# State-space stage: state products in another PSUM bank, a reordered fill and turn, weights loaded in the stage ahead

**Profiler page.** The page is one execution under the profiler, slowest core; times in us unless marked ns, Lnnn a source line. Parts: engine busy times, 40 slices in busy tenths (PEclk is TensorE's granted clock), DMA queues, the critical chain, the costliest instruction groups (busy, mean ns, idle before and its releaser), DMA issues. The chain is left out here.

```text
span 2849.2 us, 57740 instructions
## 1 busy us (share of the span) xinstructions
PE 2360.0 (83%) x20480; PEld 1620.9 (57%) x20480; DVE 1628.3 (57%) x4136; ACT 1363.7 (48%) x2098; POOL 1131.1 (40%) x1163
## 2 busy tenths in 40 slices
PE   5955576666999889888989888998897779998977
PEld 3544465555666455555545555666566646666666
DVE  4666677776113467767767653431453457667754
ACT  3521122222332387877778773521112366676652
POOL 3419999960001267755765650000462011122110
PEclk9977778797999899999999999998898989998999
DMA  4454444531101021111112101000000000000001
GB/s 145 148 157 138 129 133 152 156 104 51 37 1 41 29 64 54 54 58 46 56 48 63 42 27 46 1 0 2 1 1 8 28 1 1 0 0 0 1 1 60
DMA packets 158411, 148.26 MB, mean 52 GB/s; under 512 B 21168, under 2 KB 141104, under 8 KB 155120
## 3 DMA queue, kind: packets, MB, share of 16 engines
q1 hardware_dynamic: 138432, 105.51, 12.4%
q0 software_dynamic: 3456, 23.07, 2.2%
q10 hardware_dynamic: 16304, 16.83, 2.0%
HBM read 100.51 MB, written 40.63 MB: 50 GB/s over the span
## 5 line engine op out<-in xcount | busy, mean ns | idle before, releaser
L1628 POOL TENSOR_SCALAR a_dist<-a_dist,a_mq 128x512 f32<-128x512 f32 x512 | 357.5, 719 | 143.6 <-ACT a_mq L1567 143.6
L1671 DVE TENSOR_SCALAR_CACHE_REDUCE a_dist<-a_ring 128x512 f32<-128x512 f32 x512 | 332.3, 686 | 93.7 <-PE a_ring L1316 92.3
L1557 ACT ACTIVATE a_pT<-a_psT 128x1024 f32<-128x1024 f32 x256 | 258.0, 1024 | 123.5 <-PE a_psT L1328 116.7
L1328 PE MATMUL a_psT<-ident,a_dist 128*128 128x128 f32 x2048 | 277.1, 284 | 17.6 <-ACT a_pT L1557 17.6
L1328 PEld LDWEIGHTS a_psT<-ident,a_dist 128*128 128x128 f32 x2048 | 245.1, 147 | 49.9 <-issue 20.6
L1551 ACT ACTIVATE a_dist<-a_dist 128x2048 f32<-128x2048 f32 x128 | 237.1, 1903 | 41.1 <-DVE a_dist L1671 38.2
L1316 PE MATMUL a_ring<-a_stack 102*128 102x512 bf16 x512 | 186.6, 400 | 68.4 <-DVE a_dist L1671 32.9
L1316 PEld LDWEIGHTS a_ring<-a_stack 102*128 102x128 bf16 x512 | 48.4, 98 | 235.3 <-DVE a_dist L1671 162.7
L997 POOL TENSOR_TENSOR c_y<-c_prod 128x1024 f32<-128x1024 f32 x16 | 37.2, 2350 | 335.8 <-DVE c_prod L1030 333.9
L3032 ACT ACTIVATE ds_wtm<-ds_wg,ds_par 128x256 f32<-128x256 f32 x64 | 29.0, 500 | 284.3 <-issue 230.3
L1341 PE MATMUL a_psO<-a_pT,a_va 128*32 128x512 f32 x1024 | 137.0, 612 | 2.3 <-ACT a_pT L1557 2.3
(11 more groups left out here) (404 smaller groups left out, 5525.7 us busy)
## 6 DMA issues: line engine op xcount, KB each, us to landing
a_stack<-a_parts_dram SPq DMA_DIRECT2D x384, 64.0 KB
a_parts_dram<-a_parts SPq DMA_DIRECT2D x32, 384.0 KB, 2.5
bf_w<-in_up_w_dram POOLq DMA_DIRECT2D x10, 1024.0 KB, 7.0
bf_w<-in_down_w_dram POOLq DMA_DIRECT2D x10, 1024.0 KB, 6.0
ds_nbg<-tok_nbk ACTq DMA_DIRECT2D x128, 64.0 KB
X<-in_x_dram SPq DMA_DIRECT2D x2, 2048.0 KB, 11.2
feat_v<-di_part SPq DMA_DIRECT2D x16, 256.0 KB, 2.6
tok_nbk<-di_nbk SPq DMA_DIRECT2D x16, 256.0 KB, 3.0
```

The lines of the kernel that those rows point to most:

```text
L1328: last = turn(psT[:, u % 2, kb, q * P:(q + 1) * P], dist[:, g % 2, i, q, k * P:(k + 1) * P], core.ident[:])
L1557: a(pT[:, u // 2, u % 2], psT[:, u % 2], ACT.Exp).then_inc(exp_done, 1)
L1628: last = nc.gpsimd.tensor_scalar(d, d, -1.0, mq[:, g % 2, i, q:q + 1], ALU.mult, ALU.add)
L1671: ts(dist[:, gg % 2, i, q, :], ps[:], 1e-12, 3.0e38, ALU.max, ALU.min, accum_out=mq[:, gg % 2, i, q:q + 1]).then_inc(ring_out, 1)
```

**Old kernel.**

| | before |
|---|---|
| time, median of 3 runs | 2849.76 us (2844.16 to 2850.66) |
| the profiled execution's own time | 2851.17 us |
| its span | 2849.2 us |
| mean granted TensorE clock | 0.911 of full speed |
| TensorE busy, whole span | 2360.0 us (83%) |
| VectorE busy | 1628.3 us (57%) |
| ScalarE busy | 1363.7 us (48%) |
| GpSimd busy | 1131.1 us (40%) |
| in 2500 to 2550 us of the span (inside the stage): TensorE, VectorE, ScalarE, GpSimd busy | 45.89, 37.65, 32.30, 9.15 us of 50 |
| the same stretch: granted TensorE clock | 0.93 |

**Computes.**

```python
zxbcdt = u @ W_in
z, xBC, dt = jnp.split(zxbcdt, [D_INNER, 2 * D_INNER + 2 * NGROUPS * D_STATE], axis=-1)
dt = jax.nn.softplus(dt + dt_bias)
A = -jnp.exp(A_log)
xpad = jnp.pad(xBC, ((0, 0), (D_CONV - 1, 0), (0, 0)))
xBC = sum((xpad[:, j:j + l, :] * conv_w[:, j] for j in range(D_CONV))) + conv_b
xBC = jax.nn.silu(xBC)
...
Y_diag = jnp.einsum('bcln,bcsn,bhcls,bcshp->bclhp', Cm, Bm, Lmat, X)
decay_states = jnp.exp(A_cs[..., -1:] - A_cs)
states = jnp.einsum('bcln,bhcl,bclhp->bchpn', Bm, decay_states, X)
...
Y_off = jnp.einsum('bcln,bchpn,bhcl->bclhp', Cm, states, out_decay)
```

**Change tried.**

- A new object `StateSpaceWeights` holds the eight weight tiles; SyncE loads them in the first mixture stage, one stage ahead.
- The products of the new state go to `psX` in place of `psO`, and the transposes of the next values into `psX` wait until that state is read.
- VectorE's order in a chunk is new: state, output, inputs of the chunk after next, output from the state, convolution. The convolution was ahead of the output.
- The product of the old state with its decay (`st2`) goes from VectorE to GpSimd.
- In the fill the step sizes (`dt`) are projected first, and their chain is put among the convolutions; ScalarE takes the gates (`z`) in turn with the activations.
- The hardware loop is gone: eight turns are written out. Waits that can't bind in turn 0 are left out.
- At the end of a turn `dt_decay` and `dt_sums` of the next turn follow the addition to X, where they were ahead of it.

```diff
-def mixture_stage(nc, core, mx, tag):
+def mixture_stage(nc, core, mx, tag, beside=None):
...
+        if beside is not None:
+            @block.sync
+            def _(sp):
+                beside.load(sp)
...
+class StateSpaceWeights:
+
+
+
+    def __init__(self, core, w_in, conv_w, conv_b, dt_bias, a_log, norm_w, w_out, upto):
...
+        self.loaded = core.sem("sw_loaded")
+        self.sources = (w_in, conv_w, conv_b, dt_bias, a_log, norm_w, w_out, upto)
+
+    def load(self, sp):
+        w_in, conv_w, conv_b, dt_bias, a_log, norm_w, w_out, upto = self.sources
+        for dst, src in ((self.win[:], w_in.rearrange("(k p) n -> p k n", p=P)),
+                         (self.wout[:], w_out.rearrange("(k p) n -> p k n", p=P)),
+                         (self.cw[:], conv_w), (self.cb[:], conv_b), (self.nw[:], norm_w),
+                         (self.dtb[:], dt_bias.unsqueeze(0).broadcast_to([P, HM])),
+                         (self.neg_a[:], a_log.unsqueeze(0).broadcast_to([P, HM])), (self.tri[:], upto)):
+            sp.dma_start(dst, src).then_inc(self.loaded, 16)
...
-        def batches(eng, front, back):
-
-
-            front(0)
-            with eng.Fori(0, B // 2 - 1) as b2:
-                for u in range(2):
-                    back(b2 * 2 + u, u, 2)
-            back(B - 2, 0, 1)
-            back(B - 1, 1, 0)
+        def batches(front, back):
+
+            front()
+            for b in range(B):
+                back(b, b % 2, min(2, B - 1 - b))
...
-            pe.wait_ge(loaded, 128)
-            pe.wait_ge(prep, 1 + KI)
...
-            def front(b):
+            def front():
                 for k in range(KD):
-                    turn_rows(b, k)
-                for p in range(NP_):
-                    project(b, 0, p)
-                project_dt(b)
-                sum_dt(b, 0)
+                    turn_rows(0, k)
+                pe.wait_ge(loaded, 128)
+                pe.wait_ge(xnT_done, KD)
+                project_dt(0)
+                for p in range(NCT):
+                    project(0, 0, p)
+                sum_dt(0, 0)
+                for p in range(NCT, NP_):
+                    project(0, 0, p)
...
-                    pe.wait_ge(xdt_done, at(TPB, c))
-                    if c == 0:
+                    if c >= 2:
+                        pe.wait_ge(st_done, at(TPB - 1, c - 1))
+                    elif c:
+                        pe.wait_ge(xdt_done, at(TPB, c))
+                    elif b:
                         pe.wait_ge(yT_done, at(TPB, 0))
...
                         chunk_inputs(c + 1)
                     if c:
                         pe.wait_ge(st_done, at(TPB - 1, c))
+                        if c >= 2:
+                            pe.wait_ge(yo_done, at(TPB - 1, c - 1))
                         nc.tensor.matmul(psO[:], xbc[:, KI + 1, q], st[:], start=True, stop=True).then_inc(yo_ps, 1)
-                    else:
-                        pe.wait_ge(yo_done, at(TPB - 1, 0))
                     if more and c:
                         project(b + 1, 1 - u, 2 + c)
                     if c + 1 < TPB:
                         pe.wait_ge(xdec_done, at(TPB - 1, c + 1))
-                        pe.wait_ge(yo_done, at(TPB - 1, c))
-                        nc.tensor.matmul(psO[:], b_tok[:, c % 2, :], xdec[:, c % 2, :],
+                        pe.wait_ge(xdt_done, at(TPB, c + 2))
+                        nc.tensor.matmul(psX[:], b_tok[:, c % 2, :], xdec[:, c % 2, :],
...
-            act.wait_ge(loaded, 128)
-            a(neg_a[:], neg_a[:], ACT.Exp).then_inc(a_exp, 1)
-            act.wait_ge(prep, 1 + KI)
...
+            def front():
+                normalise(0)
+                take_rows(0)
+                for p in range(3):
+                    take_projection(0, 0, p)
+                softplus(0, 0)
+                a(neg_a[:], neg_a[:], ACT.Exp).then_inc(a_exp, 1)
+                for p in range(3, NCT):
+                    take_projection(0, 0, p)
+                silu(0, 0, 0)
+                silu(0, 0, 1)
                 for p in range(NCT, NP_):
-                    take_projection(b, 0, p)
-                softplus(b, 0)
-                normalise(b + 1)
+                    take_projection(0, 0, p)
+                    silu(0, 0, 2 + p - NCT)
+                normalise(1)
...
+                    if 0 < c < TPB - 1:
+                        pool.wait_ge(st_done, at(TPB - 1, c))
+                        tt(heads(st2[:]), heads(st[:]), spread(dv[:, ETOT, c, :], [P, HM, PM], 2),
+                           ALU.mult).then_inc(st_step, 1)
...
+            def front():
+                dt_biased(0, 0)
                 for c in range(NCT):
-                    convolve(b, 0, c)
-                dt_biased(b, 0)
-                dt_decay(b, 0)
-                dt_sums(b, 0)
+                    convolve(0, 0, c)
+                    if c == 2:
+                        dt_decay(0, 0)
+                    if c == 3:
+                        dt_sums(0, 0)
...
+                def output_from_state(c):
+                    dve.wait_ge(yo_ps, at(TPB - 1, c))
+                    dve.wait_ge(dt_act, at(6, 6))
+                    tt(heads(yo[:]), heads(psO[:]), spread(dv[:, EOUT, c, :], [P, HM, PM], 2),
+                       ALU.mult).then_inc(yo_done, 1)
+
+                def state(c):
+                    dve.wait_ge(st_ps, at(TPB - 1, c + 1))
                     if c:
-                        dve.wait_ge(yo_ps, at(TPB - 1, c))
-                        dve.wait_ge(dt_act, at(6, 6))
-                        tt(yo[:].rearrange("p (h q) -> p h q", h=HM), psO[:].rearrange("p (h q) -> p h q", h=HM),
-                           spread(dv[:, EOUT, c, :], [P, HM, PM], 2), ALU.mult).then_inc(yo_done, 1)
-                    if 0 < c < TPB - 1:
-                        dve.wait_ge(st_done, at(TPB - 1, c))
-                        tt(st2[:].rearrange("p (h q) -> p h q", h=HM), st[:].rearrange("p (h q) -> p h q", h=HM),
-                           spread(dv[:, ETOT, c, :], [P, HM, PM], 2), ALU.mult).then_inc(st_step, 1)
                         dve.wait_ge(st_step, at(TPB - 2, c))
-                    if c < TPB - 1:
-                        dve.wait_ge(st_ps, at(TPB - 1, c + 1))
-                        if c:
-                            tt(st[:], psO[:], st2[:], ALU.add).then_inc(st_done, 1)
-                        else:
-                            nc.vector.tensor_copy(st[:], psO[:]).then_inc(st_done, 1)
-                    if more and c:
-                        convolve(b + 1, 1 - u, c - 1)
+                        tt(st[:], psX[:], st2[:], ALU.add).then_inc(st_done, 1)
+                    else:
+                        nc.vector.tensor_copy(st[:], psX[:]).then_inc(st_done, 1)
...
+                chunk_inputs(0)
+                chunk_inputs(1)
+                for c in range(TPB):
+                    if c + 1 < TPB:
+                        state(c)
+                    output(c)
+                    if c + 2 < TPB:
+                        chunk_inputs(c + 2)
+                    if c + 1 < TPB:
+                        output_from_state(c + 1)
+                        if more:
+                            convolve(b + 1, 1 - u, c)
...
-        mixture_stage(nc, core, mx, "m1")
+        sw = StateSpaceWeights(core, w_in, conv_w, conv_b, dt_bias, a_log, norm_w, w_out, upto)
+        mixture_stage(nc, core, mx, "m1", sw)
         row_scales(nc, core, "r6")
-        state_space_stage(nc, core, "s1", w_in, conv_w, conv_b, dt_bias, a_log, norm_w, w_out, upto)
+        state_space_stage(nc, core, "s1", sw)
...
```

More of the change, by code:

```diff
@@ L1847, with state_space_stage @@
 KI = DI // P
-def state_space_stage(nc, core, tag, w_in, conv_w, conv_b, dt_bias, a_log, norm_w, w_out, upto):
+class StateSpaceWeights:
+    def __init__(self, core, w_in, conv_w, conv_b, dt_bias, a_log, norm_w, w_out, upto):
+        sb = core.sbuf
+        self.win = sb("sw_win", [P, KD, 2 * DI + 2 * NST + HM])
+        self.wout = sb("sw_wout", [P, KI, D])
+        self.cw = sb("sw_cw", [P, NCT, TAPS])
+        self.cb = sb("sw_cb", [P, NCT])
+        self.nw = sb("sw_nw", [P, KI])
+        self.dtb = sb("sw_dtb", [P, HM])
+        self.neg_a = sb("sw_neg_a", [P, HM])
+        self.tri = sb("sw_tri", [P, P])
+        self.loaded = core.sem("sw_loaded")
[8 more added lines that the diff above has]
+            sp.dma_start(dst, src).then_inc(self.loaded, 16)
+def state_space_stage(nc, core, tag, sw):
     with ExitStack() as ctx:
@@ L1996, in chunk_inputs @@
                     last.then_inc(x_ps, 1)
-                    pe.wait_ge(g_done, at(TPB, c))
-                    if c == 0:
+                    if c:
+                        pe.wait_ge(g_done, at(TPB, c))
+                    elif b:
                         pe.wait_ge(x_done, at(TPB, 0))
@@ L2041, in turn_gated @@
                     pe.wait_ge(yz_done, at(TPB, j + 1))
-                    pe.wait_ge(yT_done, at(TPB, j))
+                    if b or j:
```

(64 more changed lines are left out.)

71 lines of the change are left out of this document (27 added, 44 removed).

**Effect.** Faster: a run takes 1.7% less time than it did.

The changed kernel takes 2798.48 us (median of 4 runs, 2797.16 to 2803.96) against 2849.89 us for the kernel before beside it: a ratio of 0.9828, with a 95% interval of 0.9809 to 0.9846, or 51.4 us less. The profiled execution has a span of 2796.8 us, 52.4 us less than before.

A forecast was written before the change was run, and what follows sets the result against it. The prediction took TensorE to bound the turns and a chain of loads, VectorE and ScalarE the fill. Load 8.5, fill 6, matmuls 1 and turns 10 made 25.5 us off 2849.8: 2824 us, range 2808 to 2838 us.

The forecast's parts named there:

- the 15.5 us of the weight loads, the reordered fill and faster matmuls: Stage's start up to the first chunk: 8.5 us from loading a stage ahead, 6 us reordering, 1 us fewer slow matmuls.
- The turns: Eight turns of the stage: the new bank removes TensorE's wait for yo; 10 us counted of about 20 us.
- a free bank as the cure: State's product in the turns: the new bank takes away TensorE's wait for VectorE to read psO, 2.5 us each.
- the 17.8 us of waiting for yo: TensorE's wait in seven turns for VectorE to read the output from psO; other waits called small and staying.
- GpSimd's product: In the turns: an extra product of about 1.04 us ahead of the masked decays, one reason to count only 10 us.
- the shared bank: In the turns: the value bank now has two uses, one reason to count 10 of about 20 us.
- a denser TensorE: In the turns: may be granted a lower clock than 0.93, one reason to count 10 of about 20 us.
- The load: Start of the stage, 2268.73 to 2277.20 us: loading a stage ahead gives back nearly all of 8.5 us.
- The slow matmuls of the fill: Fill of the stage: a shorter idle time may spare TensorE slow matmuls, 1 us.
- The reordered fill: Fill of the stage: step-size chain put among the convolutions, 6 us net.
- the estimate of 20 us from the first convolution to the first chunk: Fill with the chain among the convolutions: some 20 us, ScalarE's table loads and gates included.
- The step-size projection in front: Fill of the stage: the projection now stands in front and costs about 2 us, deducted from the reordering's gain.

**Why the prediction was wrong.**

I forecast 2824 us, 25.5 us less; 51.4 us were measured, outside the range of 2808 to 2838 us. The direction was right. The fill gave less than forecast (11.0 us up to the first chunk, for the 15.5 us of the weight loads, the reordered fill and faster matmuls); the turns were mis-sized by a factor of four, and their mechanism was put on the wrong part of the change.

**Main cause.** The largest part of the gain comes from VectorE's order in a chunk. It now reads the results that TensorE waits for, the next values and the output from the state, ahead of the next element's convolutions and not behind them. With that order put back alone, the kernel took 2830.56 us, 32 of the 51 us, and TensorE again waited 2.7 us in each of seven turns. With the bank of the state's product put back alone, it took 2800.01 us, and five of the seven turns stayed at 50.9 us.

**The turns: 10 us forecast, 41.8 us measured** (eight turns, from TensorE's first chunk product; a turn went from 57.1 to 51.0 us). Three steps of this term failed.

- *The wait was credited to the bank.* I read that the state's product waits for VectorE to read yo, and took a free bank as the cure. But the wait ended when VectorE came to that instruction, and VectorE had come late out of a convolution (3.78 us) and still had an output and the next inputs ahead of it while yo lay ready. With the new bank and the old order the product waits just as long, 19.0 us in seven turns (18.6 us before), for the next values in psX. The new bank is shared with these values, so it moved the dependence to another result of the same queue. A bank that the state has for itself was not run with the old order.
- *Only one wait was counted, and then half of it.* I took the 17.8 us of waiting for yo, called the others small, and halved the sum for GpSimd's product, the shared bank and the clock. In a turn of the old order that ran at full clock, the waits were 2.7 us for yo, 1.6 and 0.3 us for X and 1.3 us for y, all of them results of VectorE. In the turns at a clock of 0.91 to 0.94 the wait for X is at most 0.5 us and the one for y is mostly absent: the low clock slows TensorE just enough to hide them, so their totals looked small. The new order shortened them all: 6.6 us of waits in that turn with the one for the transposed rows, 2.0 us of idle time in a turn after. The extra product on GpSimd was hidden: TensorE waits 0.2 us a turn for the masked decays.
- *The clock was taken the wrong way.* I expected a denser TensorE to be granted a lower clock than 0.93. It was granted 1.00 in six of the seven turns and 0.97 in the first. In the trace before, five of seven turns have TensorE's clock fall to 1.2 GHz right after its 2.66 us of idle time; in one of them 8 us run at 0.58 of full speed on average. TensorE's busy time for the same work fell from about 52.9 to 48.95 us a turn.

The clock and the order are not two gains to be added up. With ten extra products laid into TensorE's wait of the kernel before, the kernel took 2847.82 us, as long as without them (2847.84 us); its two turns that ran at full clock still took 55.7 and 55.9 us, since TensorE then waited for VectorE elsewhere, and so did the one of 55.7 us with the weight loads alone moved ahead. So in the old order a full clock is worth 1.4 us of the 57.1, and the other 4.7 us to 51.0 need VectorE to be on time. Seen from the new order, going back to the old one costs 4.6 us a turn, 3.1 of it by the clock.

The order needs the rest of the change for its full worth. A turn is 57.1 us with neither, 54.3 us with the order alone, 55.6 us with the rest alone and 51.0 us with both: put in alone, the order is worth 2.8 us and the rest 1.5 us; taken out alone, the order costs 4.6 us and the rest 3.3 us. So the order is the larger part and not the whole. Alone in the kernel before the order gave 15 us. VectorE still had the state's decay to do, and TensorE waited 11.4 us in seven turns for the state, against 6.4 us.

What in the rest carries its 3.3 us stays open in part. The bank does not (51.2 us a turn with the old one), and moving the addition to X ahead of the step sizes is 0.7 us. What remains is the decay on GpSimd, VectorE's semaphore instructions `core.behind(dve)` and `core.apart(dve)`, which the change drops, and the dropped loop; they were not separated. By the traces, the decays were 1.4 us of VectorE's work a turn and the pauses at the semaphore instructions 0.9 us. The loop is unlikely: in the trace before, the turn that is written out behind it took as long as those in it (57.2 us, and 56.2 to 57.9 us in the loop), and with the new order alone it was 54.4 us, against 53.6 to 55.4 us in the loop. That is an argument and no experiment.

**The load: 8.5 us forecast, 8.2 us measured where the normalisation starts.** With the loads alone moved ahead, it starts 1.4 us after the stage does, in place of 9.6 us. This step was right.

**The slow matmuls of the fill: 1 us forecast.** With the loads alone moved ahead, the stretch from the stage's start to its first chunk fell from 47.3 to 37.7 us, by 9.6 us; the 1.4 us above the load's 8.2 are faster matmuls, at a granted clock of 0.82 in place of 0.75. With the whole change that is gone again: the clock is 0.76, and the 68 matmuls of the fill keep TensorE busy for 28.4 us, against 25.6 us before.

**The reordered fill: 6 us forecast, 1.4 us measured** (from 37.7 us with the loads alone to 36.3 us). The step that failed is the estimate of 20 us from the first convolution to the first chunk; it was 2281.5 to 2304.5 us, 23 us. The step-size projection in front took 3.56 us, not 2, at a clock of 0.50. And ScalarE's three table loads (3.84 us), two for the step sizes and one for the exponential of `neg_a` behind them, now stand between the third and the fourth input, so that TensorE waits 3.71 us for it, and the granted clock of the next 12 us is 0.86. From the start of the normalisation to the first chunk the fill takes 36.3 us with the loads alone moved ahead and 36.3 us with the whole change: the new order of the chain gave nothing there, and for the same 68 matmuls TensorE was busy 3.8 us longer (28.4 us, 24.6 with the loads alone). The 1.4 us are that exponential and its table load, which stood ahead of the normalisation. ScalarE opens its first turn only 8.7 us earlier than before, since it still normalises the next element (2304.4 to 2306.4 us) when TensorE begins the first chunk.

**What to carry to other kernels.**

When an engine waits for a slower one, look at what the slower one did between the moment at which its input was ready and the instruction that released the wait: if it was other work, try its order first. A second buffer may only move the wait, as it did here, where the buffer was shared with another result of the same engine. Put what another engine waits for first, and work for the next element behind it.

Count TensorE's short waits twice: one may be followed by microseconds of a lower clock, as here behind waits of 2.66 us and of 1.31 us, and that low clock hides the waits behind it. Take their sizes from a turn that ran at full clock, if the trace has one, and the clock's worth from turns of the same kernel at either level.

**What was not expected of the hardware.**

The old order has one wait of 2.7 us in each of seven turns, and a granted clock of 0.91 to 0.97 in nearly every turn. The new order, with waits of at most 1.3 us for VectorE, has 0.96 to 1.00. An idle time of under 3 us in 57 us was thus mostly followed by some 3 to 5 us of lost time in matmuls. The length of the wait alone does not decide it: in the kernel before, the clock stayed up behind two of seven waits of 2.66 us; with the weight loads alone moved ahead, one turn with that wait kept 1.00 throughout; and it fell behind a wait of 1.31 us for y in the fifth turn of the kernel before and in the kernel with ten extra products.

VectorE's convolution steps took 0.75 us in the median and up to 2.72 us before the change, where they overlap with GpSimd's product into s_lt; after it none took over 0.755 us. But the gating of y, which now falls there, grew (before, then after, seven turns; busy us and mean ns of one):

```profile
L2311 DVE SCALAR_TENSOR_TENSOR s_y<-s_y,s_ymv,s_z 128x512 f32<-128x512 f32 x28 | 28.9, 1031 | 1.0
```

```profile
L2336 DVE SCALAR_TENSOR_TENSOR s_y<-s_y,s_ymv,s_z 128x512 f32<-128x512 f32 x28 | 46.1, 1647 | 1.0
```

The convolutions lost 21 us of busy time in seven turns (126 times 917 - 748 ns), and the gating took 17 us of them back: the collision moved to another instruction. The Trainium skill (SBUF — State Buffer, Who interferes with whom) says that a VectorE instruction with two inputs in SBUF contends with a GpSimd instruction that reads SBUF. Both of these have two, and the trace agrees: up to 2.72 us against 0.75 us for the same step.
